# First attention layer: order of transfers and of the row sums, and how its tables are built

### What does this kernel compute?

```python
def _L0_attn_ref(x, Wq, Wk, Wv, Eq, Ek, Ev):
    B, S, D = x.shape                       # 16, 256, 128
    H, hd = 16, 8
    rel = jnp.clip(r[:, None] - r[None, :], -64, 64) + 64
    q, k, v = (proj(Wq), proj(Wk), proj(Wv))
    a_q, a_k, a_v = Eq[rel], Ek[rel], Ev[rel]          # each 256 x 256 x 8
    content = jnp.einsum('bhld,bhmd->bhlm', q, k)
    rel_k = jnp.einsum('bhld,lmd->bhlm', q, a_k)
    rel_q = jnp.einsum('bhmd,lmd->bhlm', k, a_q)
    pos_pos = jnp.einsum('lmd,lmd->lm', a_q, a_k)
    attn = jax.nn.softmax((content + rel_k + rel_q + pos_pos) / hd ** 0.5, axis=-1)
    return jnp.einsum('bhlm,bhmd->bhld', attn, v) + jnp.einsum('bhlm,lmd->bhld', attn, a_v)
...
x = layernorm(x + L0_attn(x)); x = layernorm(x + L0_ffn(x))
x = layernorm(x + L1_attn(x)); x = layernorm(x + L1_ffn(x))
```

### Which lines change?

In the setup, Ev is loaded into one SBUF row, extended there by VectorE and written to DRAM in one transfer; Eq and Ek, extended as before, are written to DRAM once, and `eq_tab` and `ek_tab` are each read back in one transfer (the order of the shifted rows is reversed, and `group_mask` with it). The second half of `values` is copied by ScalarE from the first, which VectorE alone still takes from PSUM. The first x is loaded straight from the input into `xcur` during the setup. In the batch loop, the copy of the next x stands ahead of the third group's 16 stores, and `sums(0)` stands behind `maxima(2)`.

```diff
-    c["group_mask"] = (p[:, None] // HD == np.arange(LB)[None, :]).astype(f)
+    c["group_mask"] = (p[:, None] // HD == LB - 1 - np.arange(LB)[None, :]).astype(f)
...
+        tab_ext = dram("tab_ext", (2, HD, NREX))
...
+            def window_blocks(mt, hh):
+                chain = values[:, mt, hh, 0:NWIN * YW].rearrange("p (w c) -> p w c", c=YW)[:, :, VH:YW]
+                return chain.rearrange("p w (l e) -> p w l e", e=VE)[:, :, :, 0:HD]
...                 # sync, setup
+                    sp.dma_start(ev_row[:, (S - 1 - MAXD) * HD:(S + MAXD) * HD],
+                                 ev.rearrange("(a r) d -> a (r d)", a=1)).then_inc(ev_wr, 16)
                     # loads of Eq and Ek as before
-                    sp.dma_start(ev_ext[S - 1 - MAXD:S + MAXD, :], ev[:, :]).then_inc(ev_wr, 16)
-                    sp.dma_start(ev_ext[0:S - 1 - MAXD, :],
-                                 ev[0:1, :].broadcast_to((S - 1 - MAXD, HD))).then_inc(ev_wr, 16)
-                    sp.dma_start(ev_ext[S + MAXD:NREX, :],
-                                 ev[NREL - 1:NREL, :].broadcast_to((S - 1 - MAXD, HD))).then_inc(ev_wr, 16)
-                    sp.wait_ge(ev_wr, 48)
+                    sp.wait_ge(made, ROW)
+                    sp.dma_start(ev_ext.rearrange("(a r) d -> a (r d)", a=1), ev_row[:, :]).then_inc(ev_wr, 16)
+                    sp.wait_ge(ev_wr, 32)
                     sp.dma_start(ev_flip, bass.AP(ev_ext, 0, [[HD, P], [1, (LT * P + P) * HD]])).then_inc(flips, 16)
-                    sp.wait_ge(ext_ok, 1)
-                    for m in range(LB):
-                        for tab, t in ((eq_tab, 0), (ek_tab, 1)):
-                            sp.dma_start(tab[HD * m:HD * m + HD, :],
-                                         ext[:, t, LB - 1 - m:LB - 1 - m + TABW]).then_inc(tabs, 16)
-                    sp.wait_ge(pp_ok, 1)
+                    sp.wait_ge(made, EXT)
+                    sp.dma_start(tab_ext.rearrange("t d r -> d t r"), ext[:, 0:2, :]).then_inc(tabs, 16)
+                    sp.wait_ge(tabs, 16)
+                    for t, tab in enumerate((eq_tab, ek_tab)):
+                        sp.dma_start(tab[:, :], bass.AP(tab_ext, t * HD * NREX,
+                                                        [[1, LB], [NREX, HD], [1, TABW]])).then_inc(tabs, 16)
+                    sp.wait_ge(made, PP)
...                 # scalar, setup
+                    act.dma_start(xcur[:, :, :], x_in[:, 0:LT, :]).then_inc(x_copied, 16)
                     act.dma_start(X[:, :, :], x_in).then_inc(ld_x, 16)
+                    for mt in range(LT):
+                        act.wait_ge(set_ok, 5)
+                        act.wait_ge(made, CHAIN + mt)
+                        nc.scalar.copy(window_blocks(mt, 1), window_blocks(mt, 0))
...                 # vector, setup
+                    dve.wait_ge(ev_wr, 16)
+                    nc.vector.tensor_copy(row[:, 0:a, :], row[:, a:a + 1, :].broadcast_to((1, a, HD))).then_inc(made, 1)
+                    nc.vector.tensor_copy(row[:, b:NREX, :],
+                                          row[:, b - 1:b, :].broadcast_to((1, NREX - b, HD))).then_inc(made, 1)
...
-                        for hh in range(2):
-                            nc.vector.tensor_copy(chain..., windows...)
+                        nc.vector.tensor_copy(window_blocks(mt, 0), windows...).then_inc(made, 1)
...                 # vector, batch loop
                         relative_keys(1)
-                        sums(0)
                         if ahead:
                             blocks(qb, q_blk)
                         maxima(2, b)
+                        sums(0)
                         outputs(1)
...                 # sync, batch loop
-                    next_x(0)
                     next_x(1)
                     with sp.Fori(0, B - 2) as b:
-                        for g in range(3):
-                            stores(b, g)
+                        stores(b, 0)
+                        stores(b, 1)
                         next_x(b + 2)
+                        stores(b, 2)
                         stores(b, 3)
```

More of the change, by code:

```diff
@@ L203, in build_program @@
             ev_turned, pp_turned = sem("a_ev_turned"), sem("a_pp_turned")
+            ev_row = k_blk[0:1, :, :].rearrange("p h l -> p (h l)")[:, 0:NREX * HD]
             ev_flip = q_blk[:, 0:12, :].rearrange("p h l -> p (h l)")
             pp_flip = k_blk[:, 0:2, :]
-            ext_ok, prod_ok, pp_full, pp_ok, set_ok = (sem("a_ext_ok"), sem("a_prod_ok"), sem("a_pp_full"),
-                                                       sem("a_pp_ok"), sem("a_set_ok"))
+            pp_full, set_ok = sem("a_pp_full"), sem("a_set_ok")
+            made = sem("a_made")
+            ROW, EXT, PRODUCT, PP, CHAIN = 2, 3, 4, 5, 6
+            x_copied, queries_ok = sem("a_x_copied"), sem("a_queries_ok")
+            def window_blocks(mt, hh):
+                chain = values[:, mt, hh, 0:NWIN * YW].rearrange("p (w c) -> p w c", c=YW)[:, :, VH:YW]
+                return chain.rearrange("p w (l e) -> p w l e", e=VE)[:, :, :, 0:HD]
             with nc.Block() as block:
@@ L212, in _ @@
                 def _(sp):
+                    ev = T["L0_attn_Ev"]
+                    sp.dma_start(ev_row[:, (S - 1 - MAXD) * HD:(S + MAXD) * HD],
+                                 ev.rearrange("(a r) d -> a (r d)", a=1)).then_inc(ev_wr, 16)
                     for name, t in (("L0_attn_Eq", 0), ("L0_attn_Ek", 2)):
@@ L219, in _ @@
                                  allow_slow_non_contiguous=True).then_inc(ld_e, 16)
-                    ev = T["L0_attn_Ev"]
-                    sp.dma_start(ev_ext[S - 1 - MAXD:S + MAXD, :], ev[:, :]).then_inc(ev_wr, 16)
-                    sp.dma_start(ev_ext[0:S - 1 - MAXD, :],
-                                 ev[0:1, :].broadcast_to((S - 1 - MAXD, HD))).then_inc(ev_wr, 16)
-                    sp.dma_start(ev_ext[S + MAXD:NREX, :],
-                                 ev[NREL - 1:NREL, :].broadcast_to((S - 1 - MAXD, HD))).then_inc(ev_wr, 16)
-                    sp.wait_ge(ev_wr, 48)
-                    sp.dma_start(ev_flip, bass.AP(ev_ext, 0, [[HD, P], [1, (LT * P + P) * HD]])).then_inc(flips, 16)
-                    sp.wait_ge(ext_ok, 1)
-                    for m in range(LB):
-                        for tab, t in ((eq_tab, 0), (ek_tab, 1)):
-                            sp.dma_start(tab[HD * m:HD * m + HD, :],
-                                         ext[:, t, LB - 1 - m:LB - 1 - m + TABW]).then_inc(tabs, 16)
-                    sp.wait_ge(pp_ok, 1)
+                    sp.wait_ge(made, ROW)
+                    sp.dma_start(ev_ext.rearrange("(a r) d -> a (r d)", a=1), ev_row[:, :]).then_inc(ev_wr, 16)
+                    sp.wait_ge(ev_wr, 32)
+                    sp.dma_start(ev_flip, bass.AP(ev_ext, 0, [[HD, P], [1, (LT * P + P) * HD]])).then_inc(flips, 16)
+                    sp.wait_ge(made, EXT)
[5 more added lines that the diff above has]
+                    sp.wait_ge(made, PP)
                     sp.dma_start(pp_ext[:, 0:NREX], pprow[:, 0:NREX]).then_inc(pp_wr, 16)
@@ L242, in _ @@
                                      bass.AP(pp_ext, P - mt * P, [[1, P], [1, S]])).then_inc(flips, 16)
-                    sp.wait_ge(tabs, 16 * 2 * LB)
+                    sp.wait_ge(tabs, 16 * 3)
                     sp.wait_ge(ld_x, 16)
@@ L274, in _ @@
                 def _(dve):
+                    dve.wait_ge(ev_wr, 16)
+                    a, b = (S - 1 - MAXD), S + MAXD
+                    row = ev_row.rearrange("p (r d) -> p r d", d=HD)
+                    nc.vector.tensor_copy(row[:, 0:a, :], row[:, a:a + 1, :].broadcast_to((1, a, HD))).then_inc(made, 1)
+                    nc.vector.tensor_copy(row[:, b:NREX, :],
+                                          row[:, b - 1:b, :].broadcast_to((1, NREX - b, HD))).then_inc(made, 1)
                     dve.wait_ge(ld_e, 48)
@@ L280, in _ @@
                                                      ext[:, t, b - 1:b].broadcast_to((HD, NREX - b)))
-                    last.then_inc(ext_ok, 1)
-                    dve.wait_ge(ext_ok, 1)
-                    nc.vector.tensor_tensor(ext[:, 3, :], ext[:, 0, :], ext[:, 2, :], ALU.mult).then_inc(prod_ok, 1)
+                    last.then_inc(made, 1)
+                    dve.wait_ge(made, EXT)
+                    nc.vector.tensor_tensor(ext[:, 3, :], ext[:, 0, :], ext[:, 2, :], ALU.mult).then_inc(made, 1)
                     dve.wait_ge(pp_full, 1)
-                    nc.vector.tensor_copy(pprow[0:1, 0:NREX], bank[0][0:1, 0:NREX]).then_inc(pp_ok, 1)
+                    nc.vector.tensor_copy(pprow[0:1, 0:NREX], bank[0][0:1, 0:NREX]).then_inc(made, 1)
                     dve.wait_ge(ld_c, 16 * 7)
@@ L294, in _ @@
                         u = (1 - mt) * NLB
-                        for hh in range(2):
[L296 to L299, removed]
+                        nc.vector.tensor_copy(window_blocks(mt, 0), windows[:, u:u + LT * NLB, :]
```

(14 more changed lines are left out.)

### What did one profiled run look like?

One profiled execution on the slowest core, in us unless ns is written; L12 is line 12 of the kernel. 1 busy time (PEld: TensorE's weight loads), 2 busy tenths in 40 slices (PEclk: granted clock), 3 DMA queues, 4 the chain that ended last, 5 costly groups with the idle time before them and its releaser, 6 DMA issues. The chain is left out here.

```text
span 5524.1 us, 209963 instructions
## 1 busy us (share of the span) xinstructions
PE 5015.2 (91%) x86704; PEld 4191.8 (76%) x86704; DVE 3987.9 (72%) x7728; ACT 3054.5 (55%) x5635; POOL 3425.4 (62%) x2161
## 2 busy tenths in 40 slices
PE   5999999994999999999999999999999998588879
PEld 3888888883788888888888888888888887355557
DVE  3666666665888888888888888888888886554443
ACT  1333333332666666666666666666666665366654
POOL 1111111114899999998999999989999996221212
PEclk9999999997999999999999999999999999798888
DMA  1000000002222232223222322232222221000000
GB/s 42 6 6 4 5 6 6 5 5 63 74 62 62 65 81 62 62 65 80 63 62 63 81 62 62 63 80 63 63 63 71 62 63 46 4 0 0 0 5 16
DMA packets 365274, 241.47 MB, mean 44 GB/s; under 512 B 147278, under 2 KB 360924, under 8 KB 364012
## 3 DMA queue, kind: packets, MB, share of 16 engines
q1 hardware_dynamic: 362428, 232.91, 17.2%
q10 hardware_dynamic: 2480, 3.02, 0.2%
HBM read 24.58 MB, written 4.21 MB: 5 GB/s over the span
## 5 line engine op out<-in xcount | busy, mean ns | idle before, releaser
L1191 POOL TENSOR_TENSOR b_rnorm<-b_ss,neghalf 128x16 f32<-128x16 f32 x384 | 1118.5, 2913 | 76.0 <-DVE b_ss L1685 64.9
L1187 POOL TENSOR_TENSOR b_rot<-b_t 128x1024 f32<-128x1024 f32 x384 | 907.7, 2364 | 141.7 <-DVE b_t L1674 135.9
L1672 DVE TENSOR_TENSOR b_t<-psum,b_cosg 128x1024 f32<-128x1024 f32 x384 | 470.3, 1225 | 452.9 <-ACT b_sq L1552 449.7
L1196 POOL TENSOR_TENSOR b_qk<-b_rot,b_rnorm 128x1024 f32<-128x1024 f32 x384 | 731.8, 1906 | 57.9 <-POOL b_rnorm L1191 6.4
L1552 ACT ACTIVATE b_sq<-psum 128x1024 f32<-128x1024 f32 x384 | 394.0, 1026 | 510.0 <-PE psum L1307 509.9
L365 POOL TENSOR_TENSOR a_k_diag<-a_k_parts,a_head_rows 128x1024 fp32r<-128x1024 f32 x64 | 119.9, 1896 | 738.3 <-PE psum L502 668.8
L1302 PE MATMUL psum<-b_w_hi,b_xT_parts 128*128 128x512 f32 x1152 | 523.9, 455 | 30.6 <-issue 23.3
L1679 DVE TENSOR_REDUCE b_ss<-b_sq 128x16 f32<-128x1024 f32 x384 | 464.3, 1209 | 0.0
L1307 PE MATMUL psum<-b_w_hi,b_xT_parts 128*128 128x512 f32 x1152 | 458.8, 398 | 2.1 <-issue 2.1
L1303 PE MATMUL psum<-b_w_lo,b_xT_parts 128*128 128x512 f32 x1152 | 456.6, 396 | 3.0 <-issue 3.0
L1386 PE MATMUL psum<-b_wo,b_oT 128*128 128x128 f32 x3072 | 426.2, 282 | 0.8 <-ACT b_oT L1570 0.8
(11 more groups left out here) (248 smaller groups left out, 12371.8 us busy)
## 6 DMA issues: line engine op xcount, KB each, us to landing
b_v_win<-b_v SPq DMA_DIRECT2D x2304, 65.0 KB, 2.0
b_v_win<-b_v SPq DMA_DIRECT2D x1152, 32.5 KB, 1.8
oa<-XR SPq DMA_DIRECT2D x1024, 2.0 KB
xcur<-X SPq DMA_DIRECT2D x112, 128.0 KB, 2.0
b_wqkv<-in_L_ffn_Wqkv_dram SPq DMA_DIRECT2D x6, 1536.0 KB, 6.7
b_wo<-in_L_ffn_Wo_dram SPq DMA_DIRECT2D x12, 256.0 KB, 2.8
out_dram<-X SPq DMA_DIRECT2D x8, 256.0 KB, 2.3
b_w<-in_L_ffn_W_dram SPq DMA_DIRECT2D x6, 341.0 KB
```

Source lines behind the costliest of these rows:

```text
L1187: nc.gpsimd.tensor_tensor(rot[:, i, :, :], t1[:, i, :, :], t2[:, i, :, :], ALU.add).then_inc(rot_done, 1)
L1191: nc.gpsimd.tensor_tensor(rnorm[:, i, :], ss[:, i, :], neghalf[:, :], ALU.pow).then_inc(rn_done, 1)
L1196: nc.gpsimd.tensor_tensor(qk[:, i, :, :], rot[:, i, :, :], rnorm[:, i, :, None].broadcast_to((P, 16, BD)), ALU.mult).then_inc(qk_done, 1)
L1672: nc.vector.tensor_tensor(t14, x4, tab(cosg, slice(0, BD), BD), ALU.mult)
```

### How long did it take before?

| | before |
|---|---|
| time, median of 3 (lowest, highest) | 5525.84 us (5525.65, 5528.64) |
| profiled execution: time, span | 5526.1 us, 5524.1 us |
| granted TensorE clock, mean of the span | 0.962 |
| TensorE busy | 5015.2 us (91%) |
| VectorE busy | 3987.9 us (72%) |
| GpSimd busy | 3425.4 us (62%) |
| ScalarE busy | 3054.5 us (55%) |

### Faster or slower?

The edit saved 1.6% of the run time.

The changed kernel takes 5437.9 us (median of 4, from 5435.97 to 5442.13) against 5527.24 us for the kernel before beside it (median of 4, from 5525.65 to 5533.41). The ratio is 0.9839 with a 95% interval of 0.9824 to 0.9853, so 89 us are gone. The forecast was 5456 us, from 5440 to 5486: the direction was right, the gain was larger than the range allowed.

The account below looks back on a forecast made before the run. The prediction took TensorE as the chain in the batch loop and a chain of transfers in the setup. Its terms, 30 us (next x) + 18 us (ring) + 22 us (setup) = 70 us, gave 5456 us, range 5440 to 5486 us.

Parts of the forecast that it names:

- The setup: Before the batch loop: fewer table transfers start TensorE near 33 us (17 us), later copies and first x; 22 us gained.
- the copies and the first x: Setup after TensorE's start: four copies become two beside ScalarE's, about 3 us; first x no longer costs 2 us.
- The wait for the next x: Batch loop: TensorE's 2.3 us wait for x, its copy queued behind 16 stores, goes in 14 elements; about 30 us.
- The wait at the ring: Batch loop: TensorE's 1.6 us wait for VectorE to take query blocks goes; net 1.2 us in 15 elements, 18 us.
- the feared 0.4 us: Batch loop: second outputs free their banks some 2.3 us later, estimated to bring back 0.4 us as new wait.
- The strongest rival: Batch loop: sums stop TensorE 2.3 us in 15 elements, exponentials replace x wait, read-back gains nothing; about 5540 us; slower: 0.02.

### Why the prediction had the direction right and the gain too small

**Main cause.** The change made the kernel 89 us faster in three parts. The new setup starts the first element 20.6 us earlier; alone it takes the kernel to 5505.6 us, against 5526.4 us before. Sending the next x ahead of 16 stores and moving the first row sums behind the third maxima take two pauses of TensorE out of nearly every batch element. With only the copy of x put back the kernel took 5474.3 us, with only the sums put back 5475.2 us, against 5437.9 us with both in their new places. The two pauses together cost 49.7 us of idle TensorE and, by the busy time of the same matmuls, another 12.7 us, most of it lower clock.

**The setup** was forecast at 22 us, from a start of TensorE near 33 us, and is 20.6 us, from a start at 32.02 us. The start was read rightly; what follows it, the copies and the first x, gave 2.8 us (18.8 us from that start to the first transpose of x before, 16.0 after) where 5 us were forecast. With the tables again copied by 32 transfers the start was 43.9 us, so 11.9 of the 17.8 us of the earlier start come from the tables, and the rest from what else the new setup does ahead of it, where the reversed Ev, from a row extended in SBUF, is requested 6.7 us earlier. The Trainium skill, page "DMA: Bandwidth & Descriptors", section "Rules for kernel authors", says that many small transfers are better coalesced into a large one. By that rule the trace agrees: 32 transfers held the queue for 22 us, a write and two reads for 9 us. Of the 9 us, 7.6 us pass between the issue of the write and that of the first read, which has to wait until the write has landed.

**The wait for the next x** was forecast at 2.3 us in 14 elements, put at about 30 us (the product is 32), and with the copy put back the attention ended 30.2 us later. The agreement is luck, as two errors cancel. Only 24 us are idle time: 2.3 us is the mean of ten waits of 2.0 us and two of up to 3.8 us, and at those two the loop of TensorE comes round, where a pause of 3.7 us for issue stood beneath the wait for x and stays. The other 5 to 8 us are clock, which the forecast left out.

**The wait at the ring is the step that failed.** TensorE stopped for VectorE to free a bank of the two-bank ring while VectorE was in the first row sums. The forecast read 1.6 us per element, took off 0.4 us for a new wait at the second outputs, and got 18 us. Measured, the move of the sums alone is worth 32.7 us of the batch elements, and taking it back from the changed kernel costs 30.1 us of them. The idle part is 25.0 us. The stretch from the first group's relative keys to the third group's scores takes TensorE 10.64 us instead of 12.40, 1.76 us less, and of the feared 0.4 us only 0.07 us came (13.28 us instead of 13.21 from the second outputs to the third). Two smaller changes that the forecast did not have nearly cancel: TensorE's waits for the turned probabilities fall from 7.6 to 2.2 us in all, and those at the matmuls of the key blocks rise from 1.1 to 4.2 us. The remaining 7.7 us are less busy time for the same matmuls. With 32.7 us in place of 18 us, the forecast's sum is 85 us of the 89 us measured.

**The clock was missing from the sum.** The forecast counted a pause at its length. The two pauses were forecast at 48 us together and measured 49.7 us of idle time, so nearly all that the batch loop gave beyond the forecast is busy time. Behind the 2.0 us pause for x the granted clock was 0.69, and eight projections took 3.48 us instead of 1.89. This happens in some elements and not in others. Between 100 and 1190 us the clock falls nine times in the kernel before and ten times with the new setup alone, always right behind the wait for x. With only the wait for x put back it falls six times, with only the ring wait put back five times behind that wait (to 0.57 in the stretch behind 1.4 us of idle time) and twice behind the loop's own pause, and in the changed kernel once, behind that pause. The busy time of the 15712 matmuls goes with it: 1123.4 us with both pauses, 1114.9 and 1115.7 us with one, 1110.7 us with neither. The expectation that it was the x pause alone (projections at 520 ns) was wrong; with that pause alone they took 450 ns. The Trainium skill, page "TensorE: Matmul & The Clock Gate", section "HAM oscillation — how this bites in real kernels", describes a loop that falls to half clock through its un-hidden waits for transfers. The trace agrees in kind: here falls followed waits of 2.0 us for a transfer, and of 1.4 us for VectorE.

**What stays open.** Why the clock falls behind one pause and not behind the next was not tried, nor why no fall follows the ring wait while the wait for x is there. The 8.4, 7.7 and 12.7 us carry an uncertainty of about 5 us: that is how much the same loop's busy time moved when only the setup before it changed. Each comes from one execution, and the four executions with the sums put back range over 11.5 us; the medians give the same picture, 30.4 us for x moved alone, 31.3 us for the sums alone, 67.7 us for both. The 5 us behind the attention are of the size by which untouched code varies between kernels. The strongest rival, that the moved sums would stop TensorE at the ring in full, did not come about: its new waits are at most 0.3 us each. Nor did the wait for x turn into one for the exponentials, which stays at 11.3 us in all.

### What carries over to other kernels?

Where an engine paces a loop, read each of its pauses twice: the idle time before the instruction, and the durations of the same matmuls behind it against those elsewhere, with the granted clock of the stretch. A short transfer on which the pacing engine waits goes on its queue ahead of stores that nobody waits for. For work that may stand anywhere, such as row sums, find the place where the next reader is waiting for something else, and count the new wait from the timeline there and not as a share of the moved time.

### What did the runs show of the hardware that was not expected?

- A pause of TensorE of 1.4 to 2.0 us in an otherwise full loop can be followed by a stretch at a granted clock of 0.57 to 0.69. Taking two such pauses out of an element of about 75 us also took 12.7 us off the busy time of 16 elements, beyond the pauses' own length.
- With both pauses in the element, all falls of the clock (nine in the kernel before, ten with the new setup alone) stood behind the wait for x. With the ring wait as the only one of the two, five stood behind it.
- Where TensorE's unrolled loop of five elements comes round it pauses 3.7 us for issue. In the kernel before, this was covered by the wait for x (3.8 us in one such place) and could not be seen as a row of its own.
- A table of 32 KB written from 8 partitions to DRAM could be read back only 7.6 us after its issue, though the usual transfer of x (128 KB) lands in 2.0 us. The read of the reversed Ev (1.5 MB), issued 0.4 us ahead of it, landed after 7.8 us; that the write waited for it is not shown.
